# A selective-scan block on eight cores: for two of sixteen states GpSimd writes diagonals, and TensorE multiplies delta x by them

## What was changed

For chunks 0 to 6 POOL writes, for the states 13 and 15, four 128x128 diagonal matrices (the unit matrix times B of the state, broadcast along the row) in one product into the first quarter of the bT buffer. PE then makes the block as matmul(delta x block, diagonal) where it transposed a scaled block. ACT makes no rows for these states; POOL no longer scales rows of states 5 and 8 (ACT makes them all). In chunk 7 ACT makes all rows, as before. The last four slots of the D products move from 52, 54, 56, 58 to 49, 51, 57, 59.

```diff
-D_AT = [37, 40, 43, 46, 52, 54, 56, 58]
+D_AT = [37, 40, 43, 46, 49, 51, 57, 59]
...
+def diagonals_of(K):
+
+    return (13, 15) if K < LAST else ()
+
+
 def rows_of_pool(K):
 
-    return (5, 8) if K % 2 == 0 and K > 0 else (8,) if K % 2 == 1 and K < LAST else ()
-
-
-def blocks_of_pool(K, n):
-
-    return () if n not in rows_of_pool(K) else range(NC) if K % 2 == 0 else range(NC // 2, NC)
+    return ()
+
+
+def for_pool(K):
+
+    return sorted(diagonals_of(K) + rows_of_pool(K))
...
@@ scale_rows (POOL)
                 pool.wait_ge(b_ready, (s - NB + 1) * NC)
                 pool.wait_ge(BT_ready, Q + 1)
+                if n in diagonals_of(Q):
+                    if Q == 0:
+                        pool.wait_ge(BT_scaled, 1)
+                    g.tensor_tensor(bT[:, s % NB, 0].rearrange("p (i t) -> p i t", i=NC),
+                                    ident[:, :].unsqueeze(1).to_broadcast([P, NC, P]),
+                                    BT[:, q, :, n:n + 1].to_broadcast([P, NC, P]), ALU.mult).then_inc(bT_by_pool, 1)
+                    return
                 pool.wait_ge(duT_ready, NC * Q + NC)
-                for i in blocks_of_pool(Q, n):
+                for i in range(NC):
...
@@ body (POOL)
-                    if n + NB in rows_of_pool(K):
+                    if n + NB in for_pool(K):
                         scale_rows(K, q, n + NB)
...
@@ make_bT (ACT)
-                if i in blocks_of_pool(Q, n):
+                if n in for_pool(Q):
                     return
...
@@ times_x (DVE)
+                wait(dve, b_ready, (Q - 1) * NS * NC)
                 v.tensor_tensor(duT[:, q, i], bank[:, :], xn[:, i], ALU.mult).then_inc(duT_ready, 1)
...
@@ body (PE)
                         wait(pe, scan_done, unit - NBP + 1)
+                        if n in diagonals_of(K) and c == 0:
+                            pe.wait_ge(duT_ready, NC * K + NC)
                         for j in range(NC):
+                            if n in diagonals_of(K):
+                                last = t.matmul(BP[unit % NBP][:, j * P:(j + 1) * P], duT[:, q, j, c * P:(c + 1) * P],
+                                                bT[:, buffer, 0, j * P:(j + 1) * P], start=True, stop=True)
+                                continue
                             last = t.transpose(BP[unit % NBP][:, j * P:(j + 1) * P],
                                                bT[:, buffer, j, c * P:(c + 1) * P], ident[:, :])
```

More of the change, by code:

```diff
@@ L366, in rows_by_pool @@
         def rows_by_pool(K, n=NS):
-            return sum(len(rows_of_pool(k)) for k in range(K)) + sum(m < n for m in rows_of_pool(K))
+            return sum(len(for_pool(k)) for k in range(K)) + sum(m < n for m in for_pool(K))
         def rows_made(K, n):
-            by_pool_alone = sum(len(rows_of_pool(k)) for k in range(0, K, 2))
-            return K * NS + n - by_pool_alone - (sum(m < n for m in rows_of_pool(K)) if K % 2 == 0 else 0)
+            return K * NS + n - rows_by_pool(K, n)
         def events(kind, K, slot):
@@ L614, in make_bT @@
                 ins = a.activation(bT[:, s % NB, i], duT[:, q, i], ACT.Copy, scale=BT[:, q, i, n:n + 1])
-                if i == NC - 1 or i + 1 in blocks_of_pool(Q, n):
+                if i == NC - 1:
                     ins.then_inc(bT_ready, 1)
@@ L1160, in body @@
                         if c == 0:
-                            if n in rows_of_pool(K):
+                            if n in for_pool(K):
                                 pe.wait_ge(bT_by_pool, rows_by_pool(K, n) + 1)
-                            if 0 not in blocks_of_pool(K, n):
+                            else:
                                 pe.wait_ge(bT_ready, rows_made(K, n) + 1)
                         wait(pe, scan_done, unit - NBP + 1)
+                        if n in diagonals_of(K) and c == 0:
+                            pe.wait_ge(duT_ready, NC * K + NC)
                         for j in range(NC):
+                            if n in diagonals_of(K):
+                                last = t.matmul(BP[unit % NBP][:, j * P:(j + 1) * P], duT[:, q, j, c * P:(c + 1) * P],
+                                                bT[:, buffer, 0, j * P:(j + 1) * P], start=True, stop=True)
+                                continue
                             last = t.transpose(BP[unit % NBP][:, j * P:(j + 1) * P],
```

## The program it belongs to

```python
def mamba(u, W_x, W_dt, b_dt, log_A, D_param):          # 16 states n
    delta_r, Bm, Cm = split(u @ W_x.T, [64, 80], axis=-1)
    delta = softplus(delta_r @ W_dt.T + b_dt)
    A_bar = exp(delta[..., None] * -exp(log_A))
    b_el = delta[..., None] * Bm[:, :, None, :] * u[..., None]
    h = scan over time of  h = A_bar * h + b_el
    return einsum('bldn,bln->bld', h, Cm) + u * D_param

xn = layernorm(x)
out = x + mamba(xn, ...) + quantised(xn) @ quantised(weight).T + bias      # float8 e4m3 values
```

## Baseline

| what | value |
|---|---|
| median of 3 runs | 949.2 us (946.22 to 956.7) |
| the profiled execution | 949.85 us, span of its slowest core 948.0 us |
| spans of the 8 cores | 941.2 to 948.0 us |
| mean granted TensorE clock of the cores | 0.926 to 0.965 |
| busy: PE, DVE, ACT, POOL | 826.4, 874.3, 870.7, 826.0 us |

### Its profile

The page is one execution under the profiler, slowest core; times in us unless marked ns, Lnnn a source line. Parts: engine busy times, 40 slices in busy tenths (PEclk is TensorE's granted clock), DMA queues, the critical chain, the costliest instruction groups (busy, mean ns, idle before and its releaser), DMA issues.

```text
span 948.0 us, 17490 instructions; the slowest of 8 cores (941.2 to 948.0 us)
## 1 busy us (share of the span) xinstructions
PE 826.4 (87%) x6134; PEld 706.6 (75%) x6166; DVE 874.3 (92%) x989; ACT 870.7 (92%) x1647; POOL 826.0 (87%) x534
## 2 busy tenths in 40 slices
PE   5778898874479989998999899999989999998897
PEld 4777777763358876887788688778867887886787
DVE  3578889999789999999999999999999999999996
ACT  3578999998799999999999999999999999999991
POOL 4435596575599999999999999999999999999997
PEclk9577899998699999999999999999999999999999
DMA  8999999994013123311231231133114112111311
GB/s 261 310 311 297 288 311 318 341 339 160 0 45 91 46 56 101 91 46 56 87 94 46 93 102 51 48 101 91 46 52 133 63 48 88 49 52 50 101 57 67
DMA packets 40732, 118.15 MB, mean 125 GB/s; under 512 B 5091, under 2 KB 5091, under 8 KB 33478
## 3 DMA queue, kind: packets, MB, share of 16 engines
q1 hardware_dynamic: 40646, 117.04, 38.9%
HBM read 108.37 MB, written 8.65 MB: 123 GB/s over the span
## 4 chain that ended last, share of the span: by engine, by line
ACT 36%; POOL 17%; issue 8%; PE 8%; DVE 6%; POOLq 0%; DVEq 0%; ACTq 0%
ACT avals L620 16%; ACT bT L614 16%; POOL h L542 15%; DVE h L953 4%; PE BP L1167 3%; PE Y L1121 2%; ACT xn L573 2%; PE M L1032 1%; DVE xt L850 1%; ACT delta L598 1%; PE Y L1141 1%; POOL shift L511 1%; ACT xnT L585 1%; POOL xq L517 1%; ACT L600 1%
## 5 line engine op out<-in xcount | busy, mean ns | idle before, releaser
L542 POOL TENSOR_TENSOR h<-h,crep 128x1024 f32<-128x1024 f32 x256 | 598.5, 2367 | 4.6 <-DVE state L936 3.4
L1167 PE MATMUL BP<-ident,bT 128*128 128x128 f32 x2048 | 323.5, 281 | 45.4 <-DVE h L953 34.9
L620 ACT ACTIVATE avals<-delta,Aneg 128x512 f32<-128x512 f32 x512 | 357.8, 716 | 0.1
L614 ACT ACTIVATE bT<-duT,BT 128x512 f32<-128x512 f32 x482 | 341.0, 716 | 1.8 <-issue 1.8
L1167 PEld LDWEIGHTS BP<-ident,bT 128*128 128x128 f32 x2048 | 230.4, 142 | 134.8 <-DVE h L953 67.6
L953 DVE TENSOR_TENSOR_SCAN h<-avals,state,BP 128x512 f32<-128x512 f32 x256 | 308.5, 1261 | 6.8 <-PE BP L1167 6.1
L953 DVE TENSOR_TENSOR_SCAN h<-avals,BP 128x512 f32<-128x512 f32 x256 | 298.7, 1205 | 13.2 <-PE BP L1167 12.3
L1121 PE MATMUL Y<-ident,h 128*128 128x128 f32 x2048 | 305.5, 273 | 1.0 <-POOL h L542 1.0
L1121 PEld LDWEIGHTS Y<-ident,h 128*128 128x128 f32 x2048 | 239.9, 141 | 1.2 <-POOL h L542 1.2
L472 POOL TENSOR_TENSOR bT<-bT 128x1 f32<-128x1 f32 x64 | 12.2, 191 | 86.1 <-DVE bT L887 86.1
L1100 PEld LDWEIGHTS BP<-xt 128*128 128x128 f32 x384 | 56.7, 221 | 33.6 <-ACT xt L631 33.0
(11 more groups left out here) (164 smaller groups left out, 1002.6 us busy)
## 6 DMA issues: line engine op xcount, KB each, us to landing
crep<-c_rows SPq DMA_DIRECT2D x128, 256.0 KB, 3.3
h<-in_L_attn_u SPq DMA_DIRECT2D x24, 1024.0 KB, 11.1
avals<-in_L_attn_u SPq DMA_DIRECT2D x23, 1024.0 KB, 10.8
xt<-in_L_attn_u SPq DMA_DIRECT2D x8, 1024.0 KB, 7.6
duT<-in_L_attn_u SPq DMA_DIRECT2D x8, 1024.0 KB, 11.0
bT<-in_L_attn_u SPq DMA_DIRECT2D x7, 1024.0 KB, 11.2
out<-xt SPq DMA_DIRECT2D x7, 1024.0 KB, 5.9
delta<-in_L_ffn_weight SPq DMA_DIRECT2D x1, 1024.0 KB, 17.4
```

The lines of the kernel that those rows point to most:

```text
L542: g.tensor_tensor(hn, hn, crep[:, step % NCREP].unsqueeze(1).to_broadcast([P, NC // 2, L]), ALU.mult).then_inc(prod_done, 1)
L614: ins = a.activation(bT[:, s % NB, i], duT[:, q, i], ACT.Copy, scale=BT[:, q, i, n:n + 1])
L620: a.activation(avals[:, (K * NS + n) % NA, c], delta[:, q, c], ACT.Exp, scale=Aneg[:, c, n:n + 1]).then_inc(a_ready, 1)
L1167: last = t.transpose(BP[unit % NBP][:, j * P:(j + 1) * P], bT[:, buffer, j, c * P:(c + 1) * P], ident[:, :])
```

## Measured

The edit cost 1.3% of the run time.

The changed kernel took 959.66 us (median of 4 runs, 959.03 to 961.84) against 949.88 us for the kernel before beside it: ratio 1.0129, 95% interval 1.0095 to 1.0164.

A forecast was written before the change was run, and what follows sets the result against it. The prediction took GpSimd to set the end, with VectorE about 1.7 us a chunk behind. From 949.2 us it took 3.7 us for GpSimd and added 1.4 us for TensorE: 946.9, predicted as 947 us, 8 in 10 between 937 and 959.

The forecast's parts named there:

- the 3.7 us booked as GpSimd's gain: On GpSimd: 30 row scalings, 20.3 us, go and 14 diagonal products, 16.6 us together, come in; gain about 3.7 us.
- the 1.4 us charged for TensorE falling behind in seven chunks: States 13 and 15: TensorE loses about 1.1 us on VectorE over eight slots, partly absorbed; 0.2 us a chunk charged.
- The end is set by GpSimd: From 250 us on: GpSimd, busy 172.48 of 172.50 us, sets the end; VectorE about 1.7 us a chunk behind it.
- What the change takes from ScalarE alone buys little: ScalarE makes net 26 fewer scaled blocks, some 18 us less, and leaves the bounding engines; this alone buys little time.
- The diagonal for state 15 arrives about when TensorE asks for it: State 15: its diagonal is written right after GpSimd's product for state 12; nothing charged, though it can wait.
- The D products' new slots: State 12: two D slots added beside the float8 product take TensorE's lead away before the slots with diagonals.
- The slow side: Late state 15 diagonals, full 1.1 us and about 0.8 us more lost in seven chunks, no GpSimd saving: 962 us; over 1% slower 0.20.
- the 0.8 us a chunk: States 13 and 15, slow case: about 0.8 us more lost in each of seven chunks, beside the full 1.1 us.

## Afterwards

### Why the prediction was wrong

It forecast 947 us (937 to 959), within 1% of the kernel before; the changed kernel took 959.7 us, 1.3% slower. Two terms of its sum failed: the 3.7 us booked as GpSimd's gain did not come, and the 1.4 us charged for TensorE falling behind in seven chunks was far too small. Together they made a gain of 2.3 us, where the kernel lost about 10.

**The main cause.** TensorE makes a block of delta x times a diagonal in 0.89 us, where four transposes of a scaled block take 0.44 us. With the 0.44 us of the h transposes the slot takes 1.33 us, and the scans of VectorE, which come every 1.13 to 1.17 us, start 1.33 us apart and wait for it. With transposes of delta x in place of the products by the diagonal (which leaves out the scaling by B of these two states), and all the rest of the change kept, the time went from 959.7 to 950.9 us. Over the seven chunks behind the first, where the change costs 11.7 us, it took away 9.5 us. The other 2.2 us are about what the new slots of the D products cost by themselves (2.0 us in the kernel before).

**The charge for TensorE falling behind: mechanism right, term mis-sized.** The prediction had the slot at 1.32 us and said that eight such slots put TensorE 1.1 us behind. The two states with diagonals do lose 1.06 us in chunk 4 and 0.89 us in chunk 3. It then charged 0.2 us a chunk, as slack around them would absorb the rest. The traces show nothing like that. In the kernel before, TensorE is already recorded busy for 18.47 of the 18.75 us of the states 12 to 15 of chunk 4 (stretch; busy us of TensorE, its weight loads, VectorE, ScalarE and GpSimd; granted clock, DMA share, GB/s):

```profile
665.55:684.30 18.75, 18.47 (x150) 16.18 (x150) 18.38 (x26) 18.75 (x32) 18.75 (x9) 1.00 0.14 44
```
In the changed kernel it is busy in 6.65 of 6.65 us from slot 51 through state 13. The chunk loses 2.35 (chunk 3) to 2.56 us (chunk 4) in the states 12 to 15, more than half of it in states 12 and 14, which have no diagonal; it gains back 0.95 and 0.24 us before them. The replacement by transposes alone saved 1.5 to 1.7 us a chunk. What the sum put no time on is that four slots of D products and the float8 product stand in the same four states. By the distances in the trace TensorE has there 16 slots of 0.88 us, 4 x 0.45 us for D and about 1.4 us for the float8 product and the bias, 17.3 us; the doubled blocks add 8 x 0.45 us, which makes 20.9 us. Before, the four states took 18.7 us, so 1.4 us were to spare for 3.6 us. They now take 21.3 us. Two banks let TensorE run only two blocks ahead, so a free moment before state 12 can't be saved for it.

**"The end is set by GpSimd": wrong.** The prediction read this from its busy time of 172.48 of 172.50 us and booked its whole saving of 3.7 us. In the changed kernel GpSimd waits 21.1 us ahead of its products where it had waited 4.6 us, so the gain went into waiting. With GpSimd relieved of all its 20.3 us of row scaling and ScalarE doing it, and nothing else changed, the kernel took 959.5 us (ratio 1.0122) and GpSimd stood idle 32.3 us. That run loads ScalarE too, so it shows only that GpSimd's relief is not what the time follows. In the kernel before, GpSimd's lag behind the scans (start of its product against the start of the state's third scan, worked out from the trace) falls from 7.9 us at the start of an odd chunk to 0.2 us in state 7 and rises again. It is 0.2 us in the same state of the changed kernel, in which GpSimd has just waited, so GpSimd has caught up with the scans there. It is busy without a gap and still nobody waits for it. The waits of before said so. Of all the waits from 250 us on, these two are the only ones of TensorE's products for GpSimd, once each, and VectorE has none:

```profile
PE Y L1141 <- POOL xq L517: 2.2, 1, 2.2
...
PE Y L1121 <- POOL h L542: 1.0, 1, 1.0
```
The product that writes a diagonal took 1.06 us, where 1.18 was estimated. So the saving in GpSimd's work is larger than booked (20.3 - 14.8 = 5.5 us), and still nothing of it is in the time.

**"What the change takes from ScalarE alone buys little": right, though ScalarE did set the pace in odd chunks.** There, before, the scans of state 5 come 1.32, 1.30 and 1.54 us apart and not 1.17. ScalarE is busy for 87.55 of the 87.60 us of chunk 3. It ends dbl, which TensorE multiplies next, 28.8 us after the chunk's first scan, where the changed kernel has it after 26.4 us, and TensorE waits 0.35 us for ScalarE's rows at the end of the state. So the traces name ScalarE and not GpSimd, though no run relieves one of the two alone. The change clears this and gains 0.6 us in that state, 0.95 us in all by state 11 of chunk 3. With the products by a diagonal replaced by transposes and D in its old slots, what is left is the relief of GpSimd and ScalarE and the writing of the diagonals, and the kernel took 949.3 us, ratio 1.0026 (0.999 to 1.0062): no gain. Odd chunks win 0.9 us from the relief, and even ones lose 0.85 us to the diagonal that comes late. ScalarE's own saving was a little smaller than said: its busy time fell by 14.8 us (870.7 to 855.9), not by some 18.

**"The diagonal for state 15 arrives about when TensorE asks for it": right, and a limit of its own.** In the changed kernel it costs some 0.5 us once, in chunk 0 (the scans around the first slot of state 15 are 2.15 us apart there, 1.55 in chunk 4), since TensorE is late itself. Each variant that made TensorE quicker there met it in the even chunks: with transposes and D put back TensorE waited 1.07 us for it in chunk 4, and that is the loss of the even chunks.

**The D products' new slots: a small part.** The prediction had them take TensorE's lead away within state 12, and they do. Moved alone in the kernel before they left the time at 948.97 us (ratio 1.0005), though the stretch behind the first chunk grew by 2.0 us (597.5 to 599.5). Put back in the changed kernel, they gave 960.2 us, no gain: there the delay only moves to state 13. All of D ahead of state 12 gave 955.8 us, 3.8 us less. D takes its share of a stretch in which TensorE has nothing to spare, wherever in it D stands.

**The slow side.** The prediction's strongest way to slower added late diagonals to the full 1.1 us and to a gain on GpSimd that does not come, and gave 962 us. The second and the third are what happened; late diagonals were no part of it but in chunk 0. That its 962 us lies near the 959.7 us is in part luck: the 0.8 us a chunk that it added to the 1.1 us went with the late diagonals, and what was lost instead lay in states 12 and 14. It was given too little weight.

**Why a doubled block.** Four products of 128 columns in 0.89 us are 0.222 us each at a granted clock of 1.00 (2.4 GHz), a transpose 0.11 us. The Trainium skill, "FP8 and Floating Point Precision", section "TensorE Precision Notes", says that a true float32 product takes four passes through the array. In this trace the float8 product's matmul of 512 columns starts 0.21 us before the next one (671.50 and 671.71 us). An estimate from the page's four passes and this figure is 4 x 128 columns = 0.21 us, and the 0.222 us of the trace agree. The page "TensorE: Matmul & The Clock Gate" of the Trainium skill, section "Terms", calls the transpose mode four times faster for float32; here a transpose took half the time of a product (0.11 against 0.222 us), and the measurement decides.

**What stays open.** No run relieves GpSimd alone or ScalarE alone. How much could be won by writing the diagonal earlier, before the rounding passes, was not tried. Nor was another place for the two states, in a part of the chunk where VectorE has more to do beside its scans and TensorE could take a slot of 1.33 us unnoticed.

### What to carry to other kernels

An engine that is busy without a gap need not set the pace: look for who waits for it, and at its lag behind its source over a whole period. If nobody waits for it and the lag falls to nothing somewhere, what is taken from it should not be booked as a gain in time. When work moves to an engine that runs a few buffers ahead of the pacing one, compare it slot by slot with the pace, and add everything else that stands in the same slots; average slack over the period does not help. On TensorE a float32 transpose cost half of a float32 matmul of the same shape here.

### What the runs showed of the hardware

A float32 matmul of 128x128 by 128x128 leaves two records and takes 0.222 us, a transpose of the same shape one record and 0.11 us. ScalarE's activations of 128x512 are recorded with 0.71 us each but start 0.61 us apart when they stand back to back, so the recorded mean overstates what one more of them takes. The 30 row blocks that went from GpSimd to ScalarE made the stretch 12.6 us longer (610.1 against 597.5), 0.42 us each. GpSimd's product of two broadcast operands of 128x512 took 1.06 us, a little less than half of the 2.38 us of its product of 128x1024.
